# A recurrent kernel: the output is summed with the batch in rows, from tanh's own output and an x1 that is turned back

## What was changed

x1 is turned back on VectorE into rows (batch in partitions), a quarter at a time, in steps 8, 9, 10 and 15; tanh writes its output into a tile that holds a whole block, not two steps; GpSimd adds the two and writes o_r, which is stored. The rows of h take the place of W0, which is no longer needed by then, and the rows of x1 that of xs0. The tiles h_r, o_t and o_last go. The last step's sum is made on VectorE straight into o_r.

```diff
+        def h_rows(q):
+            return w0_sb[:, q]
+
+        def x1_rows(q):
+            return cols(xs0[:, q])
...
             def store(m, q):
-                sp.wait_ge(o_turned, NQ * m + q + 1)
+                sp.wait_ge(o_summed, NQ * m + q + 1)
...
             def tanh(n, t):
                 act.wait_ge(z_product, STEPS * n + t + 1)
+                if t % QT == 0:
+                    after(act, o_summed, NQ * (n - 1) + t // QT + 1)
+                row = 128 * (t % QT)
                 for at in range(0, 128, PW):
-                    nc.scalar.activation(h_r[:, t % 2, at:at + PW], z[t % 2][:, at:at + PW], ACT.Tanh).then_inc(h_done, 1)
+                    nc.scalar.activation(h_rows(t // QT)[:, row + at:row + at + PW], z[t % 2][:, at:at + PW], ACT.Tanh).then_inc(h_done, 1)
...
             def sum_x1(m, c):
                 if c == 0:
-                    after(pool, o_summed, NQ * (m - 1))
+                    after(pool, x1_turned, NQ * (m - 1))
...
             def sum_out(m, q):
-                pool.wait_ge(h_turned, PARTS * (STEPS * m + QT * q + QT + 1))
-                after(pool, o_turned, NQ * m + q - 1)
-                nc.gpsimd.tensor_tensor(
-                    o_t[:, q % 2].rearrange("p (t c b) -> p c t b", t=QT, c=NC),
-                    h_t[:, QT * q:QT * q + QT].rearrange("p t c b -> p c t b"),
-                    x1_t[:, m % 2, :, QT * q:QT * q + QT, :], ALU.add).then_inc(o_summed, 1)
+
+                size = 128 * (QT - 1 if (m, q) == (NB - 1, NQ - 1) else QT)
+                pool.wait_ge(h_done, PARTS * (STEPS * m + QT * q + size // 128))
+                pool.wait_ge(x1_turned, NQ * m + q + 1)
+                after(pool, o_stored[q], NJ * DMA * m)
+                nc.gpsimd.tensor_tensor(o_r[:, q].rearrange("p t c -> p (t c)")[:, 0:size], h_rows(q)[:, 0:size],
+                                        x1_rows(q)[:, 0:size], ALU.add).then_inc(o_summed, 1)
...
-            def turn_out(m, q):
-                dve.wait_ge(o_summed, NQ * m + q + 1)
-                after(dve, o_stored[q], NJ * DMA * m)
-                nc.vector.transpose(o_r[:, q].rearrange("p t c -> p (t c)"), o_t[:, q % 2]).then_inc(o_turned, 1)
+            def turn_x1(m, q):
+                dve.wait_ge(x1_done, NC * m + NC)
+                after(dve, o_summed, NQ * (m - 1) + q + 1)
+                nc.vector.transpose(x1_rows(q).rearrange("p (t c) -> p t c", t=QT),
+                                    x1_t[:, m % 2, :, QT * q:QT * q + QT, :].rearrange("p c t b -> p t c b")
+                                    ).then_inc(x1_turned, 1)
...
-                    if t == 8 and live(n - 1):
-                        turn_out(n - 1, 3)
-                    if t in (9, 10):
-                        turn_out(n, t - 9)
-                    if t == (15 if live(nxt) else 13):
-                        turn_out(n, 2)
+                    if t in (8, 9, 10) or (t == 15 and live(nxt)):
+                        turn_x1(n, {8: 0, 9: 1, 10: 2, 15: 3}[t])
+                    if t == 11 and not live(nxt):
+                        turn_x1(n, 3)
...
-            sum_step(NB - 1, STEPS - 1, o_last[:, :])
-            dve.wait_ge(o_last_step, 2)
-            nc.vector.transpose(o_r[:, NQ - 1, QT - 1], o_last[:, :]).then_inc(o_last_step, 1)
+            dve.wait_ge(h_done, PARTS * STEPS * NB)
+            dve.wait_ge(o_stored[NQ - 1], NJ * DMA * (NB - 1))
+            last = 128 * (QT - 1)
+            nc.vector.tensor_tensor(o_r[:, NQ - 1, QT - 1], h_rows(NQ - 1)[:, last:last + 128],
+                                    x1_rows(NQ - 1)[:, last:last + 128], ALU.add).then_inc(o_last_done, 1)
```

More of the change, by code:

```diff
@@ L121, in build @@
         xwb = sb("xwb", [128, 2, STEPS, 128])
-        h_r = sb("h_r", [128, 2, 128])
         h_t = sb("h_t", [128, STEPS, NC, B])
-        o_t = sb("o_t", [128, 2, QT * 128])
-        o_last = sb("o_last", [128, 128])
         o_r = sb("o_r", [128, NQ, QT, 128])
@@ L191, in build @@
         o_summed = sem("o_summed")
-        o_turned = sem("o_turned")
-        o_last_step = sem("o_last_step")
+        x1_turned = sem("x1_turned")
+        o_last_done = sem("o_last_done")
         o_stored = [sem(f"o_stored{q}") for q in range(NQ)]
@@ L282, in _ @@
                 store(n, 2)
-            sp.wait_ge(o_turned, NQ * NB)
+            sp.wait_ge(o_summed, NQ * NB)
             for j in range(NJ - 1):
@@ L380, in _ @@
                 window(n)
-            act.wait_ge(o_turned, NQ * NB)
+            act.wait_ge(o_summed, NQ * NB)
             j = NJ - 1
@@ L384, in _ @@
                           o_r[G * j:G * j + G, NQ - 1, 0:QT - 1]).then_inc(o_stored[NQ - 1], DMA)
-            act.wait_ge(o_last_step, 3)
+            act.wait_ge(o_last_done, 1)
             act.dma_start(out_rows[:, :, SEQ - 1], o_r[:, NQ - 1, QT - 1]).then_inc(o_stored[NQ - 1], DMA)
@@ L461, in _ @@
                 window(n)
[L463 to L469, removed]
+            sum_out(NB - 1, NQ - 1)
         @block.vector
@@ L591, in seed @@
                 nc.vector.tensor_copy(z[t % 2][:, 0:128], xwb[:, n % 2, t]).then_inc(z_seeded, 1)
[L594 to L607, removed]
             def window(n):
@@ L611, in window @@
                 for t in range(STEPS):
-                    if n == NB - 1 and t == STEPS - 1:
-                        turn_last(n)
                     if t < STEPS - 1:
@@ L621, in window @@
                         max_steps(far, 2 * (t - HALF))
-                    if t % QT == 0:
-                        after(dve, o_summed, NQ * n + t // QT + 1 - NQ)
+                    if n == NB - 1 and t == STEPS - 1:
+                        break
                     for part in range(PARTS):
                         dve.wait_ge(h_done, PARTS * (STEPS * n + t) + part + 1)
+                        row = 128 * (t % QT) + PW * part
                         nc.vector.transpose(h_t[:, t, PC * part:PC * part + PC].rearrange("p c b -> p (c b)"),
-                                            h_r[:, t % 2, PW * part:PW * part + PW]).then_inc(h_turned, 1)
+                                            h_rows(t // QT)[:, row:row + PW]).then_inc(h_turned, 1)
                     if live(nxt) and t in (0, 2, 4, 6):
```

## The program it belongs to

```python
# x: (32, 512, 512) = batch, sequence, features; cond: (32, 512)
ys = cond / sqrt(512)
d  = rsqrt(einsum('bi,io->bo', ys * ys, W0 * W0) + 1e-8)
x1 = x + einsum('bsi,io->bso', x * ys[:, None, :], W0) * d[:, None, :]
xw = einsum('ntd,dh->nth', x1, Wx) + b
h = cond
for t in range(512):
    h = tanh(xw[:, t] + h @ Wh)
    out[:, t] = x1[:, t] + h
```

## Where the time went without the edit

| | |
|---|---|
| time, median of 3 runs | 1157.98 us (1157.67 to 1158.16) |
| profiled execution: its own time, its span | 1157.98 us, 1156.0 us |
| PE (TensorE matmul) busy | 1141.1 us, 99% |
| DVE (VectorE) busy | 729.1 us, 63% |
| ACT (ScalarE) busy | 506.3 us, 44% |
| POOL (GpSimd) busy | 770.0 us, 67% |
| PE busy from 560 to 596 us | 36.00 of 36.00 us, granted clock 1.00 |
| PE busy from 1124 to 1152 us (the last block) | 26.36 of 28.00 us |

### Its profile

How to read it: one execution, slowest core, us unless ns; L and a number is a source line. 1 busy time by engine, 2 the same in 40 slices (tenths; PEclk the granted TensorE clock), 3 DMA queues, 4 the chain that set the end, 5 groups by cost and what they waited for, 6 DMA issues and landing times. The chain is left out here.

```text
span 1156.0 us, 65953 instructions
## 1 busy us (share of the span) xinstructions
PE 1141.1 (99%) x29092; PEld 907.9 (79%) x29092; DVE 729.1 (63%) x2834; ACT 506.3 (44%) x1545; POOL 770.0 (67%) x637
## 2 busy tenths in 40 slices
PE   7999999999999999999999999999999999999998
PEld 4578888888888888888888888888888888888875
DVE  6766666666666666666666666666666666665543
ACT  2444444445444445444445444445444445444431
POOL 1687666777666777667777667777667777667731
PEclk8999999999999999999999999999999999999999
DMA  9412222222222222222222222222222222211111
GB/s 202 77 49 68 60 60 71 69 61 65 63 56 72 69 55 71 61 58 72 70 58 67 63 54 73 68 57 72 60 56 73 70 59 68 60 29 40 40 40 48
DMA packets 148909, 74.60 MB, mean 65 GB/s; under 512 B 15884, under 2 KB 147088, under 8 KB 148624
## 3 DMA queue, kind: packets, MB, share of 16 engines
q1 hardware_dynamic: 147672, 69.16, 24.8%
q10 hardware_dynamic: 952, 1.23, 0.4%
HBM read 36.77 MB, written 33.55 MB: 61 GB/s over the span
## 5 line engine op out<-in xcount | busy, mean ns | idle before, releaser
L886 PE MATMUL z<-wh_sb,h_t 128*32 128x128 f32 x16384 | 555.0, 273 | 2.2 <-DVE h_t L626 1.0
L886 PEld LDWEIGHTS z<-wh_sb,h_t 128*32 128x32 f32 x16384 | 494.3, 110 | 74.5 <-issue 9.3
L626 DVE STREAM_TRANSPOSE h_t<-h_r 128x64 f32<-128x64 f32 x1024 | 190.3, 224 | 406.8 <-ACT h_r L313 406.7
L313 ACT ACTIVATE h_r<-z 128x64 f32<-128x64 f32 x1024 | 173.6, 221 | 581.0 <-PE z L886 577.7
L404 POOL TENSOR_TENSOR x_lo<-x_s,x_hi 128x512 f16<-128x512 f32 x124 | 144.4, 1165 | 179.4 <-ACT x_s L330 179.4
L400 POOL TENSOR_TENSOR x_t<-yd,x_t 128x512 f32<-128x512 f32 x128 | 163.7, 1279 | 111.5 <-DVE yd L570 111.4
L810 PE MATMUL y_ps<-xs_hi,w_hi 128*32 128x512 f16 x2176 | 225.1, 379 | 0.0
L421 POOL TENSOR_TENSOR o_t<-h_t,x_t 128x512 f32<-128x512 f32 x127 | 161.7, 1285 | 76.4 <-DVE h_t L626 67.9
L810 PE MATMUL xw_ps<-x_hi,wx_hi 128*32 128x512 f16 x1984 | 211.5, 379 | 0.0
L810 PE MATMUL xw_ps<-x_hi,wx_lo 128*32 128x512 f16 x1984 | 211.5, 379 | 0.0
L810 PE MATMUL xw_ps<-x_lo,wx_hi 128*32 128x512 f16 x1984 | 211.5, 379 | 0.0
(11 more groups left out here) (87 smaller groups left out, 889.9 us busy)
## 6 DMA issues: line engine op xcount, KB each, us to landing
out_dram<-o_r SPq DMA_DIRECT2D x508, 64.0 KB, 1.8
x_in<-in_x_dram SPq DMA_DIRECT2D x448, 64.0 KB, 2.3
x_in<-in_x_dram SPq DMA_DIRECT2D x12, 256.0 KB, 6.9
x_in<-in_x_dram SPq DMA_DIRECT2D x8, 128.0 KB, 6.7
w_sb<-in_L_cond_weight_dram ACTq DMA_DIRECT2D x4, 256.0 KB, 6.6
wx_sb<-in_L_cond_Wx_dram SPq DMA_DIRECT2D x4, 256.0 KB, 7.4
wh_sb<-in_L_cond_Wh_dram SPq DMA_DIRECT2D x4, 256.0 KB, 6.4
out_dram<-o_r SPq DMA_DIRECT2D x3, 48.0 KB
```

Of the source, the lines that this page charges most:

```text
L313: nc.scalar.activation(h_r[:, t % 2, at:at + PW], z[t % 2][:, at:at + PW], ACT.Tanh).then_inc(h_done, 1)
L626: nc.vector.transpose(h_t[:, t, PC * part:PC * part + PC].rearrange("p c b -> p (c b)"), h_r[:, t % 2, PW * part:PW * part + PW]).then_inc ...
L886: mm = nc.tensor.matmul(z[t % 2][G * j:G * j + G, 0:128], h_t[:, (t - 1) % STEPS, k], wh_sb[:, k, 128 * j:128 * j + 128], start=False, sto ...
```

## On the chip

Slower: a run takes 0.97% more time than it did.

The kernel with the change takes 1168.9 us (median of 4 runs, 1168.77 to 1169.22) against 1157.87 us before in the same comparison: ratio 1.0097, 95% interval 1.0084 to 1.0109. It is about 11 us slower. The profiled execution after has a span of 1166.8 us, against 1156.0 us before: 10.8 us to be found in the traces.

The account below looks back on a forecast made before the run. The prediction took TensorE to set the time, at 2.17 us a step. Its terms were 1158.0 + 13.5 (stalls) - 0.6 (end) = 1170.9 us, taken as 1170.5, range 1162 to 1175.

Parts of the forecast that it names:

- TensorE bounds the middle of the kernel: Middle of the kernel: TensorE is busy without a gap, one chain per step, 2.17 us a step.
- the amount of work does not change: Each engine: work hardly changes, one turn of 512 columns and one GpSimd sum per quarter; only the order changes.
- The second sum: GpSimd, step 9: the second quarter's sum can only start when the turn of x1 ends, near 555.8.
- The 0.80: ScalarE, step 11: tanh moves from 558.94 to about 559.74, 0.80 us later.
- the 1.4 that was forecast: GpSimd, after the second sum: scale_x starts at about 557.1 instead of 555.7.
- not 1.3: ScalarE, ahead of tanh of step 11: xs_high and add_bias take about 1.3 us.
- The spare time: Between tanh of step 11 and its chain: 1.03 us against 0.65 in the last block, so about 0.35 us spare.
- the loss: TensorE, 30 blocks with scale_x: 0.80 us less the 0.35 spare gives 0.45 us of stall each, 13.5 us.
- The waits in steps 12 and 13: Later waits, in steps 12 and 13 of a block: they come out inside the spare.
- The end: End of the kernel: the last transposition (0.31 us) and that of h ahead of the sum go, 0.6 us back.
- The way in which it could have ended at 1157.4: Rival, ahead of tanh of step 11: GpSimd's delay is absorbed, only the shorter end is left; chance within 0.2%: 0.11.

## Review

### Why the prediction was right, and what it mis-sized

The prediction named 1170.5 us, with a range of 1162 to 1175; the kernel took 1168.9, by the mechanism that was foreseen. Some sizes in it were off.

The main cause of the 11 us: in each of the 30 blocks with a scale_x, the output sum of the second quarter now waits on GpSimd for VectorE's turn of x1 in step 9. scale_x stands behind that sum, ScalarE waits 1.41 us for it ahead of xs_high, and tanh of step 11 and the chain after it come late, 0.39 us a block, 11.7 us in all. With scale_x put ahead of that sum, and every other part of the change kept, the kernel took 1156.18 us. With the turn of that quarter put in VectorE's idle time half a step earlier it took 1156.96. And the kernel before, with only that sum made to wait for a turn in step 9, took 1169.53. The kernel before, unchanged, took 1157.42 beside these three.

Point by point:

- TensorE bounds the middle of the kernel, and the amount of work does not change. That held: the chain's products take 273 ns each before and after, and the starts of the chains are 2.17 us apart in both except at the one step.
- The second sum would start after the turn of step 9 and move tanh of step 11 by 0.80 us. Measured against the chain before it: tanh begins 1.92 us after the start of that chain (563.47 to 565.39), and 1.14 us before (557.80 to 558.94). The move is 0.78 us. The 0.80 owes part of its closeness to two small errors that cancel. Measured against the same chain, scale_x starts 1.49 us later (555.71 to 562.87, the chains being 5.67 apart), not the 1.4 that was forecast. From the start of xs_high to tanh it takes 1.20 us (564.19 to 565.39), not 1.3.
- The spare time was put at 0.35 us and the loss at 0.45 us for each block, 13.5 us. The loss is 0.39 us, 11.7 us in all. This term was sized 1.8 us too large. The spare was the difference of two distances, from tanh to the chain that needs it: 1.03 us in the middle of the kernel and 0.65 in the last block. That difference is 0.38, not 0.35; with 0.38 the term would have come to 12.6 us. The rest is that in the stalled block the products begin 0.63 us after tanh (565.39 to 566.02), not 0.65, and that the move is 0.78: by 0.78 - (1.03 - 0.63) the loss is 0.38.
- The waits in steps 12 and 13 would stay inside the spare. Held: in all of the 30 blocks the step after 11 is longer by 0.38 to 0.42 us and those after 12 and 13 are not longer, though in the block at 560 us ScalarE waits 0.42 and 0.74 us for scale_x in steps 12 and 13.
- The end would give 0.6 us back. It gave 0.63: the last store is asked for 0.57 us after the start of tanh's second half (1163.25 to 1163.82); before, it was 1.21 (1151.82 to 1153.03).
- Not foreseen: another 0.40 us back in the last block, told below.

The sum had come to 1170.9 us, 2.0 over the measured 1168.9: about 1.8 of it is the loss of a block sized too large and 0.4 the part of the end that was not foreseen, less 0.12 by which the first chain starts later. The way in which it could have ended at 1157.4, that GpSimd's delay would be absorbed ahead of tanh of step 11, is what happened with the turn half a step earlier, at 1156.96: there tanh of step 11 begins 1.14 us after the start of the chain before it, as in the kernel before.

The output path itself became no cheaper by going in rows: one turn on VectorE and one sum on GpSimd for each quarter remain, and the sum took 1298 ns where it was 1285. What the change can bring is at the end of the kernel, about 1 us: from the first chain, which starts between 45.88 and 47.52 us in the profiled executions, to the end of the span it is 1108.6 us before, 1107.5 with scale_x put ahead of the sum and 1107.6 with the earlier turn. As a time of the whole kernel this is not clear of the noise: with scale_x ahead the ratio to before is 0.9992, and its interval (0.9982 to 1.0001) just includes no change.

### What to carry to other kernels

When a change turns "sum, then turn" into "turn, then sum", count what stands behind the sum in its engine's order, not only the sum: here the output was in no hurry, but the input of a later block stood behind it. For each such wait, compare the moment at which the engine asked before with the moment at which the other engine is now done, follow the difference to the engine that bounds the time, and take off the spare time on the way. Here scale_x was 1.49 us late, tanh 0.78 and the chain 0.38 to 0.39: idle time on ScalarE took the first part of the delay, the spare time between tanh and the chain the second. Two engines that are busy for 66% and 43% of the time can still stall one that had been busy for 99%. The size of a wait says little by itself: GpSimd's waits for the turn of x1 came to 74.0 us in the kernel after and to 74.2 with scale_x ahead of the sum, where nothing was lost. And an instruction that has its inputs long before it is needed, as x1 had here, goes in idle time ahead of the urgent one, not behind it.

### What the runs showed beside that

In the last block of the kernel before, whose step is 1.79 us and follows tanh at once, four of the steps are longer: 1.86, 1.85, 1.86 and 1.99 us. They are those after steps 0, 4, 8 and 12, where VectorE has one more wait (for the sum of the block before) ahead of its transposition of h:

```diff
-                    if t % QT == 0:
-                        after(dve, o_summed, NQ * n + t // QT + 1 - NQ)
```

Two of those transpositions in the timeline of the kernel before, the first of step 4, the second of step 5:

```profile
1132.03 0.37 DVE L626 STREAM_TRANSPOSE h_t<-h_r 128x64 f32<-128x64 f32 x2 [1.30 <-ACT h_r L313]
...
1133.82 0.37 DVE L626 STREAM_TRANSPOSE h_t<-h_r 128x64 f32<-128x64 f32 x2 [1.23 <-ACT h_r L313]
```

They begin 0.33 us after their tanh (1131.70) and 0.26 us after theirs (1133.56). The kernel before with the later wait on GpSimd shows it as well, four steps of 1.86 us in the last block. The kernel after, and both of its variants, have that wait on ScalarE in place of VectorE, and all their steps there are 1.78 to 1.79 us. That is the 0.40 us given back: 0.07, 0.06, 0.07 and 0.20. For the 0.13 by which the last of them exceeds the others no cause was found. That the wait, which had long been met, is what costs the 0.07 us was read from the places of the long steps and was not tried by itself.

The shape of the access made next to no difference either: VectorE's turn took 0.67 us whether it reordered the columns as it read (x1 after) or turned them as they lay (the output before), and GpSimd's sum 1.30 us over plain rows and 1.29 us over the reordered view.
